# Building the factors of a distance matrix token-major instead of feature-major

### What is the reference?

```python
h = relu(bn(conv1d(xc, conv1_w, 0)))
h = bn(conv1d(h, conv2_w, 8))                      # 17 taps
x_conv = transpose(relu(h + xc))
s = x @ w_se.T + b_se                              # 3 coordinates a token
sq = jnp.sum(s * s, axis=-1)
dist = sq[:, :, None] + sq[:, None, :] - 2.0 * jnp.einsum('bnd,bmd->bnm', s, s)
A = jnp.exp(-dist) * mask                          # mask: the adjacency
msg = relu(x @ w_msg.T + b_msg)
x_nmp = jnp.einsum('bnm,bmd->bnd', A, msg)
...                                                # gates of a GRU on [x_conv, x_nmp] and x
```

### What was edited?

The three coordinates become columns 128 to 130 of the message product, which is token-major, so that product now lies in two banks. VectorE adds the bias and builds 16 columns for each side in a tile F of 48 columns a chunk (left factor in columns 0 to 15, right factor in 32 to 47), in twelve steps on 3 to 24 elements a partition. TensorE turns F with four transposes into bank 6, after three taps of the convolution; ScalarE copies rows 0 to 15 to Lt and VectorE rows 32 to 47 to Rt. The distance products contract over 16 rows instead of 64. They now stand behind the whole even-tap part, and the odd-tap part stands whole behind them. The message add moves ahead of the copy of Rt.

```diff
@@ build @@
-            wmsg = tmp.enter_context(nc.sbuf_tensor("wmsg", [P, D], F32))
+            wmsg = tmp.enter_context(nc.sbuf_tensor("wmsg", [P, D + 3], F32))
-        Rt = sb("Rt", [P, N], F32R)
-        Lt = sb("Lt", [P, N], F32R)
+        F_ = sb("F_", [P, (C - 1) * 48 + P], F32R)
+        F = F_[:, 0:C * 48].rearrange("p (c k) -> p c k", c=C)
+        Rt = sb("Rt", [16, N], F32R)
+        Lt = sb("Lt", [16, N], F32R)
+        def msg_psum():
+            return ((0, C - 1, bank[3][:, 0:(C - 1) * (D + 3)].rearrange("p (c k) -> p c k", k=D + 3)),
+                    (C - 1, C, bank[1][:, 0:D + 3].rearrange("p (c k) -> p c k", k=D + 3)))
@@ ScalarE, iteration @@
-                act.wait_ge(s_s, t + 1)
-                if not first:
-                    act.wait_ge(s_slr, S_STEPS * t)
-                act.activation(Sx[SE, :], bank[1][SE, :], ACT.Identity, bias=mask[SE, 0:1]).then_inc(s_srow, 1)
...
+                act.wait_ge(s_Ft, t + 1)
+                if not first:
+                    act.wait_ge(s_dist, C * t)
+                act.copy(Lt[:], bank[6][0:16, :]).then_inc(s_Lt, 1)
@@ VectorE, iteration @@
-                dve.wait_ge(s_srow, t + 1)
+                dve.wait_ge(s_msg, t + 1)
+                st = Steps(dve, s_F, t, S_STEPS)
+                def twice(x):
+                    return x.rearrange("p c (a d) -> p c a d", a=1).broadcast_to((P, C, 2, 3))
+                def both(at, step):
+                    return F[:, :, at:at + 2 * step].rearrange("p c (a d) -> p c a d", d=step)
+                for c0_, c1, src in msg_psum():
+                    st.did(dve.tensor_tensor(sk[:, c0_:c1], src[:, :, D:], bse[:].rearrange("p (a d) -> p a d", a=1)
+                                             .broadcast_to((P, c1 - c0_, 3)), ALU.add))
+                st.wait()
+                st.did(dve.tensor_copy(both(0, 6)[:, :, :, 0:3], twice(sk[:])))
+                st.did(dve.tensor_tensor(sq[:], sk[:], sk[:], ALU.mult))
+                st.did(dve.tensor_scalar(both(32, 3), twice(sk[:]), 2.0, None, ALU.mult))
+                st.wait()
+                st.did(dve.tensor_tensor(both(0, 6)[:, :, :, 3:6], twice(sk[:]),
+                                         twice(F[:, :, 0:3].bitcast(F32)), ALU.subtract))
+                st.did(dve.tensor_reduce(nq[:], sq[:], AX.X, ALU.add, negate=True))
+                st.wait()
+                st.did(dve.tensor_scalar(both(38, 3), twice(F[:, :, 3:6].bitcast(F32)), 2.0, None, ALU.mult))
+                for at in (12, 46):
+                    st.did(dve.tensor_copy(F[:, :, at], nq[:]))
+                st.wait()
+                for at in (13, 47):
+                    st.did(dve.tensor_tensor(F[:, :, at], nq[:], F[:, :, 12].bitcast(F32), ALU.subtract))
+                st.end()
...
+                for c0_, c1, src in msg_psum():
+                    ins = dve.tensor_tensor(msg[:, c0_:c1], src[:, :, 0:D], row[:, RI["b_msg"]:RI["b_msg"] + 1, :]
+                                            .broadcast_to((P, c1 - c0_, D)), ALU.add)
+                ins.then_inc(s_msgb, 1)
+                dve.wait_ge(s_Ft, t + 1)
...
+                dve.tensor_copy(Rt[:], bank[6][32:48, :]).then_inc(s_Rt, 1)
@@ TensorE, iteration @@
-                mm(bank[1][SE, :], wse[:], xT1, True, True).then_inc(s_s, 1)
-                for c in range(C):
-                    ins = mm(bank[3][:, c * D:(c + 1) * D], xT1[:, c * P:(c + 1) * P], wmsg[:], True, True)
+                for c0_, c1, dst in msg_psum():
+                    for c in range(c0_, c1):
+                        ins = mm(dst[:, c - c0_], xT1[:, c * P:(c + 1) * P], wmsg[:], True, True)
...
-                conv(0, 0, TAPS)
-                conv(1, 0, 4)
+                conv(0, 0, 3)
+                pe.wait_ge(s_F, S_STEPS * (t + 1))
+                for c in range(C):
+                    ins = pe.transpose(bank[6][:, c * P:(c + 1) * P], F_[:, c * 48:c * 48 + P].bitcast(F32), ident[:])
+                ins.then_inc(s_Ft, 1)
+                conv(0, 3, TAPS)
...
-                pe.wait_ge(s_slr, S_STEPS * (t + 1))
-                for c in range(C):
-                    mm(bank[DIST[c]][:], Lt[0:64, c * P:(c + 1) * P], Rt[0:64, :], True, True).then_inc(s_dist, 1)
-                conv(1, 4, TAPS).then_inc(s_cv, 1)
+                pe.wait_ge(s_Lt, t + 1)
+                pe.wait_ge(s_Rt, t + 1)
+                pe.wait_ge(s_msgb, t + 1)
+                for c in range(C):
+                    mm(bank[DIST[c]][:], Lt[:, c * P:(c + 1) * P], Rt[:], True, True).then_inc(s_dist, 1)
+                conv(1, 0, TAPS).then_inc(s_cv, 1)
```

More of the change, by code:

```diff
@@ L102, in norm_apply, with build @@
                           ALU.subtract, ALU.mult).then_inc(sem, 1)
-def build(nc, x_tok, x_fm, adj_t, w1, w2, cols, rows, scal, masks, w_se, conv1, conv2, w_msg, w_ih, w_hh,
+def build(nc, x_tok, x_fm, adj_t, w1, w2, cols, rows, scal, b_se, w_se, conv1, conv2, w_msg, w_ih, w_hh,
           l2_w, l2_wt, l3_w, l3_wt, ident_in, out):
@@ L203, in build @@
         ec = sb("ec", [P, 2])
-        wse = sb("wse", [P, 64])
-        mask = sb("mask", [P, 7])
+        bse = sb("bse", [P, 3])
+        sk = sb("sk", [P, C, 3])
+        sq = sb("sq", [P, C, 3])
+        nq = sb("nq", [P, C])
+        F_ = sb("F_", [P, (C - 1) * 48 + P], F32R)
+        F = F_[:, 0:C * 48].rearrange("p (c k) -> p c k", c=C)
         Sx = sb("Sx", [P, N])
-        Rt = sb("Rt", [P, N], F32R)
-        Lt = sb("Lt", [P, N], F32R)
+        Rt = sb("Rt", [16, N], F32R)
+        Lt = sb("Lt", [16, N], F32R)
         hidT = sb("hidT", [P, 2, N])
@@ L279, in build @@
         LR = hidT
-        SE = slice(64, P)
         s_w = sem("s_w")
@@ L306, in build @@
         s_x1T = sem("s_x1T")
[L307 to L311, removed]
+        s_F = sem("s_F")
+        s_Ft = sem("s_Ft")
+        s_Lt = sem("s_Lt")
+        s_Rt = sem("s_Rt")
         s_c1 = sem("s_c1")
@@ L358, in build @@
         N_WLOAD = 10
-        PRE_STEPS = 6 + 3 + RSQRT_STEPS + 4
+        PRE_STEPS = 7 + 3 + RSQRT_STEPS + 4
         GATES = 4
-        S_STEPS = 7
+        S_STEPS = 12
         def iterations(eng, iteration):
@@ L521, in _ @@
                              (row[:, :, :], rows.rearrange("(a r) d -> a r d", a=1).broadcast_to((P, len(ROWS), D))),
-                             (ident[:], ident_in), (wse[:], w_se), (wmsg[:], w_msg), (mask[SE, :], masks),
+                             (ident[:], ident_in), (wmsg[:, D:], w_se), (wmsg[:, 0:D], w_msg),
+                             (bse[:], b_se.rearrange("(a r) -> a r", a=1).broadcast_to((P, 3))),
                              (l2wt[:, 0:D], l2_wt), (l3wt[:], l3_wt)):
@@ L980, in _ @@
             pre.did(dve.memset(c1w[:, PAD + N:], 0.0))
+            pre.did(dve.memset(F_[:].bitcast(F32), 1.0))
             dve.wait_ge(s_first, 16 * 3)
@@ new lines, in iteration @@
+                st.wait()
[6 more added lines that the diff above has]
+                st.end()
+                if not first:
+                    dve.wait_ge(s_nmp, t)
@@ L1094, in iteration @@
+                for c0_, c1, src in msg_psum():
[3 more added lines that the diff above has]
+                dve.wait_ge(s_Ft, t + 1)
                 if not first:
                     dve.wait_ge(s_dist, C * t)
-                st = Steps(dve, s_slr, t, S_STEPS)
-                st.did(dve.tensor_tensor(Sx[96:P, :], Sx[96:P, :], Sx[96:P, :], ALU.mult))
@@ L1098, in iteration @@
[L1098 to L1109, removed]
@@ L1110, in iteration @@
-                st.end()
+                dve.tensor_copy(Rt[:], bank[6][32:48, :]).then_inc(s_Rt, 1)
                 if first:
@@ L1115, in iteration @@
                     make_x2(t - 1)
[L1116 to L1120, removed]
                 if not last:
@@ L1637, in _ @@
             pe.wait_ge(s_w, 16 * N_WLOAD)
-            pe.wait_ge(s_pre, 6 + 2)
+            pe.wait_ge(s_pre, 7 + 2)
             a34 = col[:, CI["l3_a1"]:CI["l3_a1"] + 2]
@@ L1780, in _ @@
             last_layer(slot)
[L1783 to L1799, removed]
 def kernel(**inputs):
@@ L1806 @@
     a = {k: np.asarray(v) for k, v in inputs.items()}
-    factors = np.zeros((64, 6), np.float32)
-    for d in range(3):
-        for part in range(4):
-            factors[3 * part + d] = [part % 2 == 0, part % 2, 0, 2 * (part < 2), 2 * (part > 1), 0]
-        for part in range(2):
-            factors[32 + 3 * part + d] = [part == 0, part, 0, 0, 0, -1]
-            factors[38 + 3 * part + d] = [0, 0, -1, part == 0, part, 0]
     B, N, D = a["x"].shape
@@ L1839 @@
         "scal": np.concatenate([a["L0_gnn_eps"], a["L3_gnn_a_b"]]),
-        "masks": distance_rows(a["L1_gnn_b_se"], factors), "w_se": s_columns(a["L1_gnn_w_se"]),
+        "b_se": a["L1_gnn_b_se"], "w_se": a["L1_gnn_w_se"].T,
         "conv1": a["L1_gnn_conv1_w"][:, :, 0].T, "conv2": a["L1_gnn_conv2_w"].transpose(1, 2, 0),
```

### What did one profiled run look like?

How to read it: one execution, slowest core, us unless ns; L and a number is a source line. 1 busy time by engine, 2 the same in 40 slices (tenths; PEclk the granted TensorE clock), 3 DMA queues, 4 the chain that set the end, 5 groups by cost and what they waited for, 6 DMA issues and landing times.

```text
span 855.5 us, 15290 instructions
## 1 busy us (share of the span) xinstructions
PE 816.4 (95%) x4577; PEld 620.0 (72%) x4577; DVE 681.6 (80%) x1756; ACT 441.5 (52%) x855; POOL 365.2 (43%) x419
## 2 busy tenths in 40 slices
PE   9899999999999999999999998868899999999995
PEld 7668768768778778778778676767867767676663
DVE  5958779779779779779679678699689999668896
ACT  1242442442343442432442443289799998278883
POOL 0523423413414314324324323100777777159996
PEclk9999999999999999999999999955999999999998
DMA  7021121121120120220230200080023334134422
GB/s 260 14 74 59 42 100 52 46 98 43 55 98 30 68 98 22 77 98 12 86 98 12 86 25 25 15 296 0 25 76 109 99 86 146 61 123 136 130 93 62
DMA packets 49216, 67.06 MB, mean 78 GB/s; under 512 B 3680, under 2 KB 21920, under 8 KB 49056
## 3 DMA queue, kind: packets, MB, share of 16 engines
q1 hardware_dynamic: 48752, 66.53, 24.0%
q10 hardware_dynamic: 432, 0.15, 0.1%
HBM read 49.86 MB, written 16.81 MB: 78 GB/s over the span
## 4 chain that ended last, share of the span: by engine, by line
PE 49%; issue 19%; DVE 14%; POOL 9%; ACT 8%; DMA 1%; POOLq 0%; DVEq 0%; SPq 0%
PE bank L1469 20%; PE wide L1469 5%; PE bank L1473 4%; PE bank L1475 4%; PE bank L1474 4%; PE bank L1690 3%; ACT zT L870 2%; ACT AT L870 2%; PE bank L1703 2%; POOL c_lo L657 2%; POOL msg L663 2%; PE bank L1479 2%; PE wide L1703 1%; POOL xk L641 1%; DVE AT L1131 1%
## 5 line engine op out<-in xcount | busy, mean ns | idle before, releaser
L1473 PE MATMUL bank<-c_hi,conv_hi 128*128 128x256 f32 x416 | 121.6, 292 | 1.6 <-POOL c_lo L657 1.6
L1475 PE MATMUL bank<-c_hi,conv_lo 128*128 128x256 f32 x416 | 117.2, 282 | 0.0
L1474 PE MATMUL bank<-c_lo,conv_hi 128*128 128x256 f32 x416 | 116.8, 281 | 0.0
L1473 PEld LDWEIGHTS bank<-c_hi,conv_hi 128*128 128x128 f32 x416 | 78.4, 189 | 11.6 <-issue 7.1
L1474 PEld LDWEIGHTS bank<-c_lo,conv_hi 128*128 128x128 f32 x416 | 78.4, 189 | 0.6
L1475 PEld LDWEIGHTS bank<-c_hi,conv_lo 128*128 128x128 f32 x416 | 78.3, 188 | 0.0
L806 ACT ACTIVATE AT<-bank 128x512 f32<-128x512 f32 x48 | 27.1, 609 | 92.7 <-PE bank L1469 92.7
L709 POOL TENSOR_SCALAR zT<-AT,c,d 128x512 f32<-128x512 f32 x64 | 56.4, 885 | 29.6 <-PE bank L1690 19.2
L87 POOL TENSOR_TENSOR na_y<-na_v,power 128x4 f32<-128x4 f32 x16 | 16.5, 1029 | 108.0 <-DVE na_v L81 108.0
L700 POOL TENSOR_TENSOR AT<-AT,hidT 128x512 f32<-128x512 f32 x32 | 40.7, 1272 | 49.3 <-ACT hidT L862 49.3
L1163 DVE SCALAR_TENSOR_TENSOR nT<-trT,ghT 128x512 f32<-128x512 f32 x16 | 11.1, 693 | 60.8 <-ACT trT L829 60.8
(11 more groups left out here) (303 smaller groups left out, 2311.0 us busy)
## 6 DMA issues: line engine op xcount, KB each, us to landing
adj<-adj_t SPq DMA_DIRECT2D x20, 1024.0 KB, 7.2
xk<-x_tok SPq DMA_DIRECT2D x16, 256.0 KB, 2.8
xT<-x_fm SPq DMA_DIRECT2D x16, 256.0 KB, 3.0
x_dram<-c1w SPq DMA_DIRECT2D x16, 256.0 KB, 2.0
wh_dram<-whk SPq DMA_DIRECT2D x16, 256.0 KB, 2.0
ebc<-ei_dram SPq DMA_DIRECT2D x16, 256.0 KB, 3.4
whk<-wh_dram SPq DMA_DIRECT2D x16, 256.0 KB, 2.6
hp_dram<-nT SPq DMA_DIRECT2D x16, 256.0 KB, 2.0
```

The lines of the kernel that those rows point to most:

```text
L1473: pe.matmul(out_, w[0], x[0], start=start, stop=False)
L1474: pe.matmul(out_, w[0], x[1], start=False, stop=False)
L1475: return pe.matmul(out_, w[1], x[0], start=False, stop=stop)
```

### How long did it take before?

| | us |
|---|---|
| median of 3 runs | 857.89 (857.73 to 858.1) |
| the profiled execution, its own time | 857.27 |
| span of the profiled execution | 855.5 |
| TensorE busy (products) | 816.4 (95%) |
| VectorE busy | 681.6 (80%) |
| ScalarE busy | 441.5 (52%) |
| GpSimd busy | 365.2 (43%) |

### What was expected?

TensorE was taken to set the pace, busy 32.46 of 32.50 us; 0.4 us saved per iteration, less 0.1 us of wait, left 0.3 to 0.35, some 5.5 us in all: 852.3 us, range 846 to 859.

### What happened to the run time?

Run time went up by 0.86%.

The changed kernel takes 865.68 us (median of 4 runs, 864.53 to 866.91) against 858.0 us before (857.73 to 858.53): ratio 1.0086, interval 1.0074 to 1.0099. It is 7.7 us slower. The profiled execution has a span of 862.7 us; before it was 855.5 us.

The account below looks back on a forecast made before the run.

Parts of the forecast that it names:

- twelve small steps at 1.8 us: On VectorE, building the factors: five dependent groups at about 0.2 us and seven more issues at about 0.1 make 1.8 us.
- nearly a tie with TensorE: At the new meeting point: factors done near 226.1 to 226.5, TensorE's nine convolution products near 226.2; 0.1 us wait per iteration.
- The way to end slower: Twelve steps beside GpSimd's splitting take 3 us, TensorE waits 0.9 us per iteration, about 866 us; slower given 0.16.
- VectorE's relief: Twelve steps replace a 6.1 us VectorE chain, relieving it by some 3 us; not the limit, at most the odd tenth.
- TensorE's balance, 1.0 us out and 0.6 us in: TensorE's queue loses the coordinate product, gains four transposes (0.50 us) and a convolution break (0.1): 0.4 us less per iteration.

### Why was the prediction wrong?

It forecast 852.3 us, some 5.5 us faster, and the kernel became 7.7 us slower. The main cause: TensorE waits 1.0 us in each iteration ahead of the four transposes (the turns) of the factors, because VectorE's twelve small steps take 2.88 us and not 1.8, held up by GpSimd's subtractions. With those cut to one column the steps took 1.55 us and the kernel 846.67 us; with the turns merely moved from three taps of the convolution to six, 849.44 us.

- *The step that failed: twelve small steps at 1.8 us, so nearly a tie with TensorE and 0.1 us of wait.* The price came from a small step that ran with GpSimd idle (0.17 us for 128x4). For that condition it was about right: 1.63 us in the first iteration, where the subtractions come later. (Its own terms, five steps at 0.2 and seven at 0.1 us, add up to 1.7, not 1.8.) In the steady loop three steps on 24 elements took 0.47, 0.73 and 0.69 us, and they ended 0.04, 0.03 and 0.04 us after GpSimd's three subtractions. The wait came out at 1.0 us in place of 0.1. The kernel before had already shown it. Its GpSimd timeline has the same subtractions from 224.69 to 227.98, through most of the microseconds in which the new steps were to run (near 224.3 to 226.5), and on VectorE's timeline, of two masked steps on 64x512 at one line, the one beside GpSimd took 0.88 us and the one without it 0.55 us:

```profile
224.69 2.10 POOL L657 TENSOR_TENSOR c_lo<-hidT,c_hi 128x264 fp32r<-128x264 f32 x2
226.76 1.22 POOL L657 TENSOR_TENSOR c_lo<-c1w,c_hi 128x264 fp32r<-128x264 f32 x1
```

```profile
227.38 0.88 DVE L1104 TENSOR_SCALAR Sx<-Rt,mask 64x512 f32<-64x512 f32 x1
...
229.09 0.55 DVE L1104 TENSOR_SCALAR Sx<-Rt,mask 64x512 f32<-64x512 f32 x1
```

- The Trainium skill's page "SBUF — State Buffer", section "Who interferes with whom", states the rule: VectorE and GpSimd share a pair of ports under a lock held for a whole instruction, which copies, casts and tensor_scalar can need in their two-port modes, and two-input steps when both inputs are in SBUF. The trace agrees: in the changed kernel a cast, a tensor_scalar and a tensor_tensor were held up (0.47, 0.73 and 0.69 us), and the two steps that read one input from TensorE's result bank in PSUM (0.22 us together, at 226.91) were not, with GpSimd busy from 226.41. The runs show that GpSimd's subtractions hold the steps up; that it happens through this lock is the Trainium skill's account, which no run separates from another conflict of the two engines.
- *The way to end slower was named, with its size:* the twelve steps run beside GpSimd and take 3 us, TensorE waits 0.9 us, 866 us. Measured: 2.88 us, 1.0 us, 865.68 us. The mechanism was in hand and was given too little weight. That the time agrees so closely is partly luck: two terms that were not in that sum, the smaller saving at the turn of the GRU output (0.78 us in place of 1.0) and VectorE's relief (0.39 us), both below, go opposite ways.
- *TensorE's balance, 1.0 us out and 0.6 us in,* held on its second side: without the wait, the stretch with turns and break grew by 0.57 us. But the saving arrived at the turn of the GRU output as 0.78 us, as TensorE there came too early and waited 0.26 us for the gate arithmetic, which had itself become longer (5.78 us instead of 5.41): GpSimd's work, which follows TensorE's product for the first of the two convolutions, now began 3.08 us after the first gate step instead of 4.24 and ran further into that arithmetic. With the 1.0 us product put back in front, the arithmetic took 5.47 us and the time was 865.13 us, unchanged: in this stretch TensorE's work was no longer what set the time.
- *VectorE's relief, "at most the odd tenth",* was too small. VectorE was relieved by 2.4 us and not 3, yet TensorE's stretch from the hidden layer to the last gate product fell from 16.62 to 16.23 us. About half of that is one turn of a VectorE result: it started 0.44 us after the product ahead of it before (214.10 to 214.54) and 0.23 us after it now (216.75 to 216.98), so TensorE had waited for VectorE there, though its busy time did not show it.
- With the wait covered by three taps more ahead of the turns, the change is worth 9.3 us (849.44 against 858.78), more than the 5.5 us forecast.

### What carries over to other kernels?

Many tiny steps on VectorE are cheap only while GpSimd is quiet: here each one that was held up ended with GpSimd's instruction, 0.03 or 0.04 us behind it, and so cost up to 0.73 us where it costs 0.17 alone. Before pricing them, lay the other engine's timeline over the microseconds in which they will run. When a change puts a new meeting point into the queue of the engine that sets the pace, leave work ahead of it for the slow case, as three taps more did here.

### What was not expected of the hardware?

A step on 24 elements a partition took 0.73 us beside GpSimd and 0.17 us without it, over four times as long, and this repeated within 0.01 us in each of the eleven steady iterations from 128 to 459 us. Shifting the two engines against each other did not lessen the total. With the 1.0 us product put back, the first of the twelve steps started 0.5 us before GpSimd's first subtraction and not 0.5 us after it; then four steps were caught instead of three, and from the first gate step to the last of the twelve it took 8.56 us, beside 8.58. Whether the two-input step on 12 elements (0.16 us at 227.55) went unhindered only because it fell between two instructions of GpSimd (one ended at 227.60, the next starts at 227.56 in the trace) isn't settled.
